# Four graph layers on one core: attention vectors spread by GpSimd, one W2 chunk moved, each norm's second half on ScalarE

### Which function is being tuned?

```python
x = _layernorm(x + L0(x))   # graph attention, 8 heads of 768, then one head of 768
x = _layernorm(x + L1(x))   # typed linear, messages over 2048 edges, dense chain, own layer norm
x = _layernorm(x + L2(x))   # graph attention, 4 heads of 512, then one head of 768
x = _layernorm(x + L3(x))   # relational attention, 3 relations, 4 heads, then 1 head

# a head of L0 or L2:
h = (x @ W).reshape(n, heads, out_ch)
alpha_src = jnp.einsum('nhc,hc->nh', h, a_src)      # the vectors of the change
alpha_dst = jnp.einsum('nhc,hc->nh', h, a_dst)
e = jax.nn.leaky_relu(alpha_src[src] + alpha_dst[dst], NEG_SLOPE)
# softmax of e over the edges of each dst, weighted sum of h[src], bias, elu, then @ W2

def _layernorm(x, axis=-1, eps=1e-05):
    m = jnp.mean(x, axis=axis, keepdims=True)
    v = jnp.var(x, axis=axis, keepdims=True)
    return (x - m) / jnp.sqrt(v + eps)
```

### What does the change do?

The vectors of heads 1 to 3 of layer 0 are loaded as one row each into free rows of `lay`, and GpSimd copies them to all partitions of G. The six loads of the edge inputs go out after chunk 20 instead of chunk 10. In layer 2 the first W2 chunk stands before the spread of the last head. `norm_x` makes the first half on VectorE and leaves the second to ScalarE, as scale and bias (a new column of `mv`). At the end of layer 1's chain each half is split right behind its addition.

```diff
+        SPREAD = (1, 2, 3)
+        def vrow(g):
+            q = 32 * (g - SPREAD[0])
+            return [lay[q:q + 1, 1 + j, :] for j in range(2)]
...
             def load_arow(g):
+                if g in SPREAD:
+                    for j, name in enumerate(("L0_gnn_a_src1", "L0_gnn_a_dst1")):
+                        sp.dma_start(vrow(g)[j], io[name][g:g + 1, :]).then_inc(ev(f"arow{g}"), 16)
+                    return
...
-                for g in range(3, G0F + 1):
+                for g in range(4, G0F + 1):
                     if n == L0W1[g - 3, 1] + RAW + 2:
...
-                if n == 3:
-                    load_arow(1)
-                if n == 4:
-                    load_arow(2)
-                if n == 10:
+                if n in (2, 3, 4):
+                    load_arow(n - 1)
+                if n == 20:
                     sp.dma_start(lay[:, 0, 0:ET * EA], io["edge_attr_32"]...
...
-                sp.wait_ge(ev("normed"), h + 1)
+                sp.wait_ge(ev("normed1" if h else "normed"), 1)
...
             g = G2 + H2 - 1
+            w2(G2, 0, L2W2[0, 0], True, False)
             spread(g)
             aggregate_T(g - 1)
-            w2(G2, 0, L2W2[0, 0], True, False)
             w2(G2, 1, L2W2[0, 1], False, False)
             turn(g)
...
+            def norm_half(k, last=False, summed=False):
+                act.wait_ge(ev("shift"), k)
+                src = HP[:, 1, 0:HALF] if summed else half(X[:, :], 1)
+                act.activation(half(X[:, :], 1), src, ACT.Identity, bias=mv[:, 4:5], scale=mv[:, 3:4])\
+                   .then_inc(ev("normed1" if last else "ts_src1"), 1)
...
             def dots(g):
-                dve.wait_ge(ev(f"arow{g}"), 32)
+                if g in SPREAD:
+                    dve.wait_ge(ev("vectors"), 2 * g)
+                else:
+                    dve.wait_ge(ev(f"arow{g}"), 32)
...
             def norm_x(k, last=False, summed=False):
                 stats_end(k)
-                for h in range(2):
-                    src = HP[:, h, 0:HALF] if summed else half(X[:, :], h)
-                    ins = dve.tensor_scalar(half(X[:, :], h), src, mv[:, 0:1], mv[:, 3:4], ALU.subtract, ALU.mult)
-                    done(ins, "normed" if last else f"ts_src{h}")
+                done(dve.scalar_tensor_tensor(mv[:, 4:5], mv[:, 0:1], -1.0, mv[:, 3:4], ALU.mult, ALU.mult), "shift")
+                src = HP[:, 0, 0:HALF] if summed else half(X[:, :], 0)
+                ins = dve.tensor_scalar(half(X[:, :], 0), src, mv[:, 0:1], mv[:, 3:4], ALU.subtract, ALU.mult)
+                done(ins, "normed" if last else "ts_src0")
...
-                if g == 4:
+                if g == 6:
                     dve.wait_ge(ev("ld_edge"), 16 * 5)
...
                 done(dve.tensor_tensor(half(xm[1], h), TP[:, h, 0:HALF], half(hT, h), ALU.add), "joined")
-            for h in range(2):
                 dve.wait_ge(ev("x_hi"), 1 + h + 1)
                 dve.tensor_tensor(half(xlo, h), half(xm[1], h), half(xhi, h).bitcast(F32), ALU.subtract).then_inc(ev("chain2"), 1)
...
             pool.memset(eW1, 0.0).then_inc(ev("edge_zeros"), 1)
+            pool.wait_ge(ev("consts"), 5)
+            pool.wait_ge(ev("edge_zeros"), 1)
+            for g in SPREAD:
+                pool.wait_ge(ev(f"arow{g}"), 32)
+                if g == 3:
+                    pool.wait_ge(ev("weights"), 1)
+                for j in range(2):
+                    pool.partition_broadcast(arow(g)[j], vrow(g)[j]).then_inc(ev("vectors"), 1)
+                pool.wait_ge(ev("vectors"), 2 * g)
             pool.memset(lay[:, 1:3, :], 0.0).then_inc(ev("ea_zeros"), 1)
```

More of the change, by code:

```diff
@@ L150, in build @@
         st = sb("st", [P, 2, 6])
-        mv = sb("mv", [P, 4])
+        mv = sb("mv", [P, 5])
         neghalf = sb("neghalf", [P, 1])
@@ L1107, in _ @@
                 hid_out(n)
+            norm_half(1, summed=True)
             act.wait_ge(ev("xm"), 2)
@@ L1164, in _ @@
                 act.activation(half(xhi, h), half(xm[1], h), ACT.Copy).then_inc(ev("x_hi"), 1)
+            norm_half(2)
             xt_half(3, 0)
@@ L1188, in _ @@
             turned_out(G2F)
+            norm_half(3, summed=True)
             def xrT_out(r):
@@ L1281, in _ @@
             act.activation(weight3_T(H3)[:, 2 * P:RN], SB[:, 1, 0:P], ACT.Copy).then_inc(ev("turned2_out"), 1)
+            norm_half(4, last=True)
         @block.vector
```

### What did one profiled run look like?

One profiled execution on the slowest core, in us unless ns is written; L12 is line 12 of the kernel. 1 busy time (PEld: TensorE's weight loads), 2 busy tenths in 40 slices (PEclk: granted clock), 3 DMA queues, 4 the chain that ended last, 5 costly groups with the idle time before them and its releaser, 6 DMA issues.

```text
span 446.3 us, 6023 instructions
## 1 busy us (share of the span) xinstructions
PE 419.5 (94%) x2340; PEld 340.5 (76%) x2340; DVE 242.5 (54%) x539; ACT 142.2 (32%) x206; POOL 7.6 (2%) x19
## 2 busy tenths in 40 slices
PE   6999799999999999999999999999989989979994
PEld 3576677877866799998589979995456669978962
DVE  6766585888333587220044453053684656368856
ACT  2133345434112410001058862100123217436420
POOL 3000000000000000000000000000000000000000
PEclk9999899999999999999999999999999999999999
DMA  8999999999987508999991004393888937500001
GB/s 292 389 395 391 398 402 401 401 400 395 385 313 229 201 2 344 354 401 367 350 306 49 1 1 142 142 356 107 298 310 316 396 137 285 210 1 1 1 0 37
DMA packets 41620, 110.53 MB, mean 248 GB/s; under 512 B 4356, under 2 KB 4977, under 8 KB 41336
## 3 DMA queue, kind: packets, MB, share of 16 engines
q1 hardware_dynamic: 41160, 110.12, 66.8%
q10 hardware_dynamic: 432, 0.02, 0.1%
HBM read 109.74 MB, written 0.39 MB: 247 GB/s over the span
## 4 chain that ended last, share of the span: by engine, by line
PE 57%; issue 20%; DVE 9%; DMA 7%; SPq 4%; ACT 2%; POOL 0%; POOLq 0%; DVEq 0%; ACTq 0%
PE AC L443 15%; PE AC L686 11%; DMA raw<-L_gnn_W_dram 7%; PE HP L443 5%; PE AC L744 2%; PE TP L539 2%; PE HP L774 2%; PE SB L790 2%; PE TP L774 2%; PE SB L443 2%; PE TP L735 2%; DVE parts L1299 2%; PE HP L458 1%; PE HP L457 1%; PE HP L456 1%
## 5 line engine op out<-in xcount | busy, mean ns | idle before, releaser
L443 PE MATMUL AC<-raw,elT 128*128 128x384 f32 x256 | 85.6, 486 | 0.0
L1299 DVE TENSOR_TENSOR parts<-raw,parts 128x1152 fp32r<-128x1152 f32 x46 | 60.4, 1354 | 30.3 <-ACT parts L987 30.0
L443 PEld LDWEIGHTS AC<-raw,elT 128*128 128x128 f32 x256 | 47.2, 190 | 29.3 <-issue 0.4
L987 ACT ACTIVATE parts<-raw 128x1152 fp32r<-128x1152 f32 x46 | 51.4, 1157 | 19.3 <-DMA raw<-L_gnn_W_dram 13.8
L686 PE MATMUL AC<-lay,raw 128*128 128x128 f32 x432 | 48.9, 275 | 0.0
L686 PEld LDWEIGHTS AC<-lay,raw 128*128 128x128 f32 x432 | 48.5, 192 | 0.2 <-issue 0.2
L443 PE MATMUL HP<-raw,xT 128*128 128x384 f32 (+1 forms) x108 | 41.8, 534 | 0.1
L456 PE MATMUL HP<-parts 128*128 128x384 f32 x102 | 37.3, 365 | 1.4 <-DVE parts L1304 0.6
L457 PE MATMUL HP<-parts 128*128 128x384 f32 x102 | 34.9, 342 | 0.0
L458 PE MATMUL HP<-parts 128*128 128x384 f32 x102 | 34.7, 340 | 0.0
L443 PEld LDWEIGHTS HP<-raw,xT 128*128 128x128 f32 x108 | 19.8, 191 | 15.8 <-issue 8.9
(11 more groups left out here) (252 smaller groups left out, 572.9 us busy)
## 6 DMA issues: line engine op xcount, KB each, us to landing
raw<-L_gnn_W_dram SPq DMA_DIRECT2D x42, 1152.0 KB, 13.5
raw<-L_gnn_W_type_dram SPq DMA_DIRECT2D x12, 1152.0 KB, 7.7
raw<-L_gnn_W_dram SPq DMA_DIRECT2D x16, 768.0 KB, 5.4
raw<-L_gnn_msg_W_dram SPq DMA_DIRECT2D x6, 1152.0 KB, 14.3
raw<-L_gnn_agg_W_dram SPq DMA_DIRECT2D x4, 1152.0 KB, 7.8
G<-L_gnn_a_src_dram SPq DMA_DIRECT2D x10, 384.0 KB, 11.7
G<-L_gnn_a_dst_dram SPq DMA_DIRECT2D x10, 384.0 KB, 13.1
raw<-L_gnn_W_dram SPq DMA_DIRECT2D x6, 384.0 KB, 5.5
```

The lines of the kernel that those rows point to most:

```text
L443: last = pe.matmul(o, left(kt), w[:, j, a:b], start=start and j == 0, stop=stop and j == k - 1)
L987: act.activation(hi_of(k), half_of(k), ACT.Copy).then_inc(ev("hi_made"), 1)
L1299: dve.tensor_tensor(lo_of(k), half_of(k), hi_of(k).bitcast(F32), ALU.subtract).then_inc(ev("lo_made"), 1)
```

### How fast was the old version?

| what | before |
|---|---|
| time, median of 3 (lowest to highest) | 450.55 us (447.98 to 451.21) |
| profiled execution's own time | 448.09 us |
| its span in the profile | 446.3 us |
| TensorE (PE) busy | 419.5 us, 94% |
| VectorE (DVE) busy | 242.5 us, 54% |
| ScalarE (ACT) busy | 142.2 us, 32% |
| GpSimd (POOL) busy | 7.6 us, 2% |
| mean granted clock of TensorE | 0.990 |

### What happened to the run time?

New time over old: 0.9844, so faster.

The changed kernel takes 443.01 us (median of four, 442.15 to 443.64) where the kernel before took 450.34 (447.98 to 451.21; a fourth execution has moved its median from the 450.55 above). The ratio is 0.9844, with a 95% interval of 0.9803 to 0.9886: about 7 us less.

A forecast was written before the change was run, and what follows sets the result against it. TensorE was taken to bound the kernel, waiting behind a saturated queue in the first 90 us. Queue relief 5, W2 chunk 1.4 and early split 1.0 sum to 7.4 us off 450.55: about 443.2 us, range 439.5 to 447.5.

The forecast's parts named there:

- The vectors and the edge loads together free 7 us of queue time, of which 5 come through: Layer 0: less queue traffic lands chunks of heads 3 and 4 4 to 7 us earlier; 5 us counted as gain.
- The copies on GpSimd are free unless they take some 10 us each: Layer 0: broadcasts unpriced; at 10 us each, head 3's dots wait some 20 us, kernel about 463 us; slower 0.07.
- The clock's loss behind the 2.9 us wait is part of the gain, 1.6 us: Layer 0: TensorE's granted clock of 0.67 costs a third of 5 us, 1.6, which the queue relief clears.
- The W2 chunk fills a 1.45 us wait: Layer 2: eight matmuls fill the 1.45 us in which the last spread waited, gaining 1.4 us.
- The early split is worth 1.0 us: End of layer 1: splitting the first half early starts out_W before a 1.11 us pair of subtractions, gaining 1.0 us.
- The norms come to nothing: Norms: second half runs beside the first, 0.69 us each, but a small step adds about 0.2 us; net nothing.

### Why was the prediction right, and where it wasn't?

The total was right: 443.2 us was forecast, 443.01 measured. The main cause of the outcome is the one that it put first: six vector loads of 384 KB each leave a saturated queue, so that the cut W1 chunks no longer wait for landings. With the loads and the copies changed alone, the kernel took 444.94 us against 449.53 (ratio 0.9889, interval 0.9858 to 0.9919), 5.0 us by the ratio; the 2.90 us wait of head 2's softmax fell to 0.52. Its rival, that the rest of the change carried most, falls: without the loads and copies the kernel took 446.53 us, and heads 2 and 3 still waited 3.9 us. But the exact hit was in part luck: at equal granted clock the loads gave less than the 5 us forecast, and the spread of that clock made up for it.

Step by step:

- *The vectors and the edge loads together free 7 us of queue time, of which 5 come through.* The step was about 1.5 us too large, and the make-up was off. Between executions of like clock, mostly 0.994, the kernel with the old loads and the rest of the change took 446.53 us, the changed kernel 443.01: 3.5 us. In the traces, layer 0's norm moved from 155.31 us with the old loads to 151.70 with the loads and copies changed alone: 3.6. The edge loads gave nothing that can be seen: put back at their old place, the kernel took 443.21 us against 443.01, and that norm stood at 151.60 us. What the vectors free by themselves is larger than what arrived: with no copies at all (heads 1 to 3 then use head 0's vectors), the norm stood at 150.90 us, 4.4 ahead of its place with the old loads.
- *The copies on GpSimd are free unless they take some 10 us each.* This is the step whose mechanism failed. A copy took 1.0 to 1.6 us, far below the 10 feared, but while copies ran some of VectorE's operations were stretched, a comparison from 0.23 to 0.96 us, a dot product from 0.96 to 1.54, and TensorE's wait at head 0 grew from 0.49 to 2.19 us. The prediction had a price for GpSimd's own time and none for its neighbour's. Counted from the start of head 0's first dot product, layer 0's norm came 1.5 to 1.9 us later with the copies than without them. No total shows that price: without copies the kernel took 442.74 us against 443.01, at a slightly lower clock. Held back until head 0's softmax was done, the copies stretched head 1 instead (1.66 us of wait), and the kernel took 444.34 us.
- *The clock's loss behind the 2.9 us wait is part of the gain, 1.6 us.* Not borne out where it was placed. With the old loads and the rest of the change, a wait of 2.47 us at the same place was passed at full clock; but what TensorE won there it mostly lost at head 3, where it waited 1.39 us instead of 0.27, and layer 0's norm came only 0.4 us earlier (155.31 us against 155.71). Clock is in the medians all the same. Over 23 executions of the kernel before, the eight with a mean clock of 0.996 or more had a median of 448.05 us, the five at 0.983 to 0.987 one of 450.94. The changed kernel's four had 0.992 to 0.994, the six with the loads and copies changed alone 0.996 or 0.997. By that spread, the 7 us between the medians hold an estimated 1 to 2 us that go with the clock of the kernel before; whether the change caused this is open.
- *The W2 chunk fills a 1.45 us wait.* Right: the last spread of layer 2 waits for nothing, and from the norm ahead of layer 2 to the one behind it the trace shortened from 59.33 to 58.18 us, 1.2, or 1.4 with the 0.2 that the first of these norms now costs more.
- *The early split is worth 1.0 us.* Right: between the norm of layer 0 and layer 1's own the trace went from 143.69 to 142.62 us (0.1 of it by the norm), and TensorE starts out_W when the product ends, with one pause of 0.28 us.
- *The norms come to nothing.* Off by about half a microsecond: the small step takes 0.2 us ahead of both halves, and the first half alone sets what follows in two norms and at the end. By the traces the four norms cost 0.4 to 0.5 us; the timing with the norms undone, 444.91 us with executions from 442.54 to 447.37, couldn't show it.

So errors nearly cancelled: the loads, with the contention on VectorE that wasn't foreseen, gave some 3.5 us at equal clock instead of 5, the norms cost half a microsecond, and the spread of the granted clock in the kernel before gave 1 to 2 us to the difference of the medians.

### What carries over to other kernels?

A vector loaded to all 128 partitions costs the queue its copied size: 384 KB in the trace's DMA issues, an estimated 1 us at the 400 GB/s that the queue moved here, for 3 KB of content. Where a stage waits for landings, load the row and spread it on an idle engine, and place the spreading where VectorE has slack, since an idle GpSimd is not free when its work slows the engine beside it (here by 1.5 to 1.9 us). Compare milestones of traces beside the medians, and look at each execution's mean clock before giving a difference of a microsecond or two to a cause.

### What did the runs show of the hardware?

GpSimd's copies and some operations of VectorE stretch each other. A copy to 128 partitions of 768 float32 took 1.01 us with VectorE nearly idle, 1.15 to 1.57 beside it, as the mean of a group. Of VectorE's operations, most of those with both inputs in SBUF were stretched (two additions of 128x128 from 0.62 to 1.21 us, a dot product from 0.96 to 1.54), and so was a `tensor_scalar` on SBUF (0.23 to 0.96), while a copy out of PSUM took 0.56 us either way. The Trainium skill, on the page "SBUF — State Buffer", section "Who interferes with whom", says that VectorE and GpSimd share a pair of ports, that a VectorE instruction with two SBUF inputs contends with a GpSimd instruction that reads SBUF, and that `tensor_scalar` can contend too. These traces agree in which operations were stretched, with the durations above. A memset on GpSimd left splits with two SBUF inputs at 2.63 us for two in the changed kernel.

TensorE's granted clock fell to half, 1.2 GHz, for a few microseconds, and at different places in executions of nearly the same program: at 52 to 55 us and 400 to 403 us in the kernel before, at 396 to 398 us in the changed kernel, at 259 to 262 us in the kernel without copies. It did not fall at 52 us in the kernel with the old loads and the rest of the change, though TensorE had just waited 2.47 us there, against 2.90 in the kernel before. So one trace each doesn't tell where a kernel loses its clock.
